# Second attention of a two-layer mLSTM/linear-attention and MoE block: engine programs re-ordered, expert results added into the output by scatters

## The edit

It does five things, and DVE, ACT, PE and POOL each get a new written order for the second attention's loop.

1. The rows of batch j+1 are centred in iteration j, just behind `attended(j-1)`, and their transposes stand before the scores of j on PE. The scores of batch j are made in iteration j (before: j+1), the normalised rows of j-1 in j (before: j-2 in j), so the loop has 10 iterations instead of 11.
2. `normed` on DVE makes only -mean/deviation (128x2); the normalised rows themselves are made on ACT by two activations of 128x256 with scale and bias.
3. `choose` also takes the gap of its group, ACT its exponential (`ratios`), which travels as a third word with each scattered row (1036 bytes for a row instead of 1032). The three weight operations after the loop are gone.
4. The totals (16 products) follow the last group's ranks on PE, in the same PSUM bank; `slots` of the last group comes after them.
5. POOL scatters one batch in each iteration from j = 4 on, in two halves around `squared_roots`. SP writes each finished batch of `x_all` to `y_sum` in HBM (256 KB each). In the experts DVE makes each row's weight from the third word (six operations of 128x1 instead of two) and multiplies the result by it (one more operation of 128x256); POOL's scatter adds into `y_sum` and waits for the one before to have landed. The whole output block is gone: SP and ACT each copy half of `y_sum` (1 MB) from HBM to the output.

```diff
@@ second attention: POOL's loop
-                    for j in range(ENDS + 1):
-                        if j < B:
-                            keys(j)
-                        if 2 <= j <= B + 1:
-                            low_part(j - 2)
-                        if j % 2 == 0 and j // 2 + 1 < NQT:
-                            roots(j // 2 + 1)
-                        if j in (5, 6):
-                            scatter(j - 5)
...
-                    for b in range(5, B):
-                        scatter(b)
+                    keys(0)
+                    for j in range(ENDS):
+                        if j % 2 == 1 and (j + 1) // 2 < NQT:
+                            roots((j + 1) // 2)
+                        s0 = 2 * (j - 4) if j >= 4 else None
+                        if s0 is not None:
+                            scatter(s0 // 2, 0)
+                        if 1 <= j <= B:
+                            squared_roots(j - 1)
+                        if s0 is not None:
+                            scatter(s0 // 2, 1)
+                        if j + 1 < B:
+                            keys(j + 1)
+                        if 1 <= j <= B:
+                            low_part(j - 1)
+                    for b in range(ENDS - 4, B):
+                        scatter(b, 0)
+                        scatter(b, 1)
@@ ACT
+                    def normed(b):
+                        act.wait_ge(nm_ready, b + 1)
...
+                            last = act.activation(xs[:, b % 2, t], x_all[:, i], ACT.Identity, bias=nmr[:, i:i + 1], scale=rr[:, i:i + 1])
@@ ACT's loop
+                        if j < B:
+                            query_squares(j)
+                        if j + 2 < B:
+                            key_exponents(j + 2)
+                        if j + 1 < B:
+                            query_exponents(j + 1)
+                        if 1 <= j <= B:
+                            normed(j - 1)
+                        if j + 1 < B:
+                            key_powers(j + 1)
+                        if 1 <= j <= B:
+                            copied(j - 1)
+                            high_part(j - 1)
+                        if j in chosen_in:
+                            ratios(chosen_in[j])
@@ PE's loop
+                    queries(0)
                     for j in range(ENDS):
+                        if j + 1 < B:
+                            queries(j + 1)
                         if j < B:
+                            scores(j)
                         if 1 <= j <= B:
+                            transposed(j - 1)
                         if j in chosen_in:
                             rank(chosen_in[j])
+                        if j < B:
+                            attended(j)
+                        if 1 <= j <= B:
+                            logits(j - 1)
@@ DVE
                     def normed(b):
+                        n = tiles_of(b)
                         dve.wait_ge(r2_ready, b + 1)
+                        dve.scalar_tensor_tensor(nmr[:, n], mv[:, n, 0], -1.0, rr[:, n], ALU.mult, ALU.mult).then_inc(nm_ready, 1)
@@ DVE's loop (new)
+                        if j < B:
+                            queries(j)
+                        if 1 <= j <= B:
+                            attended(j - 1)
+                        if j + 1 < B:
+                            centred(j + 1)
+                        if j < B:
+                            query_powers(j)
+                        if j + 1 < B:
+                            keys(j + 1)
+                        if 1 <= j <= B:
+                            normed(j - 1)
                         if j % 2 == 0 and j // 2 + 1 < NQT:
                             first_stats(j // 2 + 1)
+                        if j in chosen_in:
                             choose(chosen_in[j])
                         if j < B:
+                            weights(j)
                         if j in chosen_in:
                             slots(chosen_in[j])
@@ experts: DVE, POOL, and the copy to the output
+                        chain(dve.tensor_tensor(ys[:, i % NY], yp[:, i % 2, D:2 * D], ys[:, i % NY], ALU.add))
+                        dve.tensor_scalar(ys[:, i % NY], ys[:, i % NY], w, None, ALU.mult).then_inc(ys_ready, 1)
...
                     def store(i):
                         pool.wait_ge(ys_ready, i + 1)
-                        pool.indirect_dma_start(y_buf[:, :], bass.IndirectOffsetOnAxis(ap=y_at[:, i % NA:i % NA + 1], axis=0),
-                                                ys[:, i % NY], None).then_inc(y_out[i % NY], 16)
+                        if i:
+                            pool.wait_ge(y_added, 16 * i)
+                        pool.indirect_dma_start(y_sum[:, :], bass.IndirectOffsetOnAxis(ap=y_at[:, i % NA:i % NA + 1], axis=0),
+                                                ys[:, i % NY], None, compute_op=ALU.add).then_inc(y_added, 16)
...
+            def copy_out(eng, k):
+                eng.wait_ge(y_added, 16 * NBLK)
+                eng.dma_start(out[k * HT:(k + 1) * HT, :].rearrange("(a r) d -> a (r d)", a=P),
+                              y_sum[BLK + k * HT:BLK + (k + 1) * HT, :].rearrange("(a r) d -> a (r d)", a=P)).then_inc(stored[k], 16)
```

More of the change, by code:

```diff
@@ L44 @@
 RS = T + BLK
-META = 2
+META = 3
 PW = 2 * D + 2 * META
@@ L1043, in program @@
         space = Space(aux, wstage[:, :], region)
-        wgt = [space.cut(P, NT) for _ in range(2)]
         block_e = space.cut(P, NBLK, dt=I32)
@@ L1096, in program @@
             slot = space.cut(P, 2, NT, dt=I32)
-            m1, m2, gap, e2, g1 = (space.cut(P, NT) for _ in range(5))
+            m1, m2, gap = (space.cut(P, NT) for _ in range(3))
             meta = space.cut(P, META, NT)
@@ new lines, in scores @@
+                    def scores(b):
+                        q = pq.rearrange("p (c t) -> p c t", c=NC)
+                        kk = pk[:, b % 2].rearrange("p (c t) -> p c t", c=NC)
+                        pe.wait_ge(pq_ready, b + 1)
+                        pe.wait_ge(pk_ready, b + 1)
+                        if b:
+                            pe.wait_ge(w_ready, b)
+                        for cc in range(NC):
+                            pe.matmul(sps[:, 0:S], kk[:, cc, 0:P], q[:, cc, :], start=(cc == 0), stop=(cc == NC - 1))
+                        for cc in range(NC):
+                            last = pe.matmul(sps[:, S:SW], kk[:, cc, P:S], q[:, cc, P:S], start=(cc == 0), stop=(cc == NC - 1))
+                        last.then_inc(s_ready, 1)
@@ L1448, in _ @@
                     first_stats(0)
+                    centred(0)
                     keys(0)
@@ L1515, in program @@
             ys = space.cut(P, NY, D, pool=0)
-            side = space.cut(P, NA, pool=0)
+            second, ratio, share, gate_w = (space.cut(P, NA, pool=0) for _ in range(4))
             y_at = space.cut(P, NA, dt=I32, pool=0)
```

319 lines of the change are left out of this document (133 added, 186 removed).

## What the kernel has to compute

```python
def _L1_xattn_ref(query, key, value):          # query = layernorm(x), key = value = ctx
    q, k = phi(query), phi(key)                 # phi(x) = (elu(x) + 1) ** 5
    scores = jnp.einsum('btc,bsc->bts', q, k) * decay      # decay: causal, nearly 1
    scale = scores.sum(axis=-1) + EPS
    return jnp.einsum('bts,bsc->btc', scores, value) / scale[..., None]

def _L1_ffn_ref(x, Wg, bg, W1, b1, W2, b2):    # x = layernorm(x); 8 experts, 2 for each row
    gate_probs = softmax(x @ Wg + bg)
    topk_probs, topk_idx = top_k(gate_probs, 2); topk_probs /= sum(topk_probs)
    y_e = gelu(x @ W1[e] + b1[e]) @ W2[e] + b2[e]
    return sum of the two experts' y_e, weighted by topk_probs
x = x + _L1_xattn_ref(_layernorm(x), ctx, ctx)
x = x + _L1_ffn_ref(_layernorm(x), ...)
```

## Where the time went without the edit

| | us |
|---|---|
| median of 3 runs | 644.94 (642.57 to 645.04) |
| the profiled execution, its own time | 644.34 |
| its span, first to last instruction | 642.6 |
| second attention and routing | 249.8 to about 391.6 |
| experts, first product to last landing | 396.7 to about 617.4 |
| output | 617.4 to 642.6 |

### Profiler output for the unedited kernel

The page is one execution under the profiler, slowest core; times in us unless marked ns, Lnnn a source line. Parts: engine busy times, 40 slices in busy tenths (PEclk is TensorE's granted clock), DMA queues, the critical chain, the costliest instruction groups (busy, mean ns, idle before and its releaser), DMA issues. The chain is left out here.

```text
span 642.6 us, 13513 instructions
## 1 busy us (share of the span) xinstructions
PE 480.6 (75%) x4367; PEld 361.3 (56%) x4429; DVE 390.0 (61%) x1071; ACT 293.7 (46%) x720; POOL 327.7 (51%) x429
## 2 busy tenths in 40 slices
PE   1969999985788784365657313999999999999910
PEld 1836776652454452254545203888888888888710
DVE  3434688998888984577677532544555555555427
ACT  0235586746799885554432001544444443343300
POOL 3519698855888786242455760344333344344410
PEclk9989999979899998777667555999999999999975
DMA  8824442210233231110110225111111111110039
GB/s 270 124 76 159 157 153 84 92 57 12 87 100 96 68 100 35 33 34 17 42 49 34 74 99 173 43 45 48 47 51 50 52 52 51 51 52 27 26 108 309
DMA packets 51012, 52.04 MB, mean 81 GB/s; under 512 B 21792, under 2 KB 39456, under 8 KB 50816
## 3 DMA queue, kind: packets, MB, share of 16 engines
q1 hardware_dynamic: 43168, 36.93, 19.6%
q0 software_dynamic: 3408, 9.34, 4.1%
q10 hardware_dynamic: 4368, 4.90, 2.2%
HBM read 38.54 MB, written 12.62 MB: 80 GB/s over the span
## 5 line engine op out<-in xcount | busy, mean ns | idle before, releaser
L1653 ACT ACTIVATE region<-ehp,aux 128x128 f32<-128x128 f32 x312 | 88.8, 368 | 117.4 <-PE ehp L1596 113.9
L1668 POOL CAST vaug<-region 128x512 bf16<-128x512 f32 x78 | 48.1, 616 | 138.2 <-ACT region L1653 138.2
L1596 PE MATMUL ehp<-aux,w1hi 128*128 128x128 bf16 x1248 | 110.1, 220 | 0.9 <-DVE aux L1698 0.5
L1596 PE MATMUL ehp<-aux,w1lo 128*128 128x128 bf16 x624 | 107.8, 220 | 0.0
L1596 PEld LDWEIGHTS ehp<-aux,w1hi 128*128 x1248 | 98.3, 99 | 5.8 <-DVE aux L1698 0.7
L1609 PE MATMUL eyp<-w2pair,vaug 128*128 x275 | 93.3, 379 | 0.0
L1612 PE MATMUL eyp<-w2pair,vaug 128*128 x312 | 78.7, 273 | 1.9
L1712 DVE TENSOR_TENSOR aux<-eyp,wstage 128x256 f32<-128x256 f32 x39 | 16.6, 425 | 74.6 <-PE eyp L1609 74.6
L1596 PEld LDWEIGHTS ehp<-aux,w1lo 128*128 x624 | 61.5, 99 | 0.0
L1705 DVE TENSOR_TENSOR vaug<-region,vaug 128x512 bf16<-128x512 f32 x78 | 50.2, 683 | 1.8 <-POOL vaug L1668 1.8
L771 ACT ACTIVATE w2pair<-argp,w2pair 128x128 f32<-128x128 f32 x128 | 36.3, 369 | 24.8 <-PE argp L593 24.6
(11 more groups left out here) (268 smaller groups left out, 1075.2 us busy)
## 6 DMA issues: line engine op xcount, KB each, us to landing
wstage<-in_wall SPq DMA_DIRECT2D x64, 256.0 KB, 2.6
aux<-row_buf SPq DMA_DIRECT2D x39, 129.0 KB, 2.1
x_all<-in_x SPq DMA_DIRECT2D x4, 512.0 KB, 9.5
w2pair<-in_ctxT ACTq DMA_DIRECT2D x2, 1024.0 KB, 12.1
vaug<-in_ctx SPq DMA_DIRECT2D x16, 128.0 KB, 4.0
aux<-in_ctxT SPq DMA_DIRECT2D x8, 256.0 KB, 2.7
out_x<-x_all SPq DMA_DIRECT2D x8, 256.0 KB, 4.4
w2pair<-in_w1T SPq DMA_DIRECT2D x2, 512.0 KB, 4.4
```

The costliest lines, as they stand in the source:

```text
L1596: last = pe.matmul(hp[:, j % 2, f, :], w1(cc * NF + f, part), xT[:, j % 2, cc, xpart, :], start=(cc == 0 and n == 0), stop=(cc == NC - 1 a ...
L1653: last = act.activation(hf[:, j % 2, f * BLK:(f + 1) * BLK], hp[:, j % 2, f, :], ACT.Gelu, bias=b1T[:, bass.ds(e * NF + f, 1)])
L1668: pool.tensor_copy(hhi[:, j % 3, n], hf[:, j % 2, n]).then_inc(hi_done, 1)
```

## Expected

The prediction took the second attention to be a chain of waits with no engine busy. From 644.34 us it took off 27.6 for the attention and 8.3 net for experts and output: 608.4, rounded 608.5, range 597 to 621.

## Measured

Change in run time: -4.3%.

| | kernel before | changed kernel |
|---|---|---|
| median, us | 644.99 (4 runs, 642.57 to 646.11) | 616.49 (4 runs, 615.73 to 618.31) |
| ratio | | 0.9567, 95% interval 0.9532 to 0.9602 |
| the profiled execution: its time, its span | 644.34, 642.6 | 618.31, 616.6 |

The change saves 4.3%, 28.5 us. The forecast was 608.5 us with a range of 597 to 621: the result is inside the range and 8 us above the forecast, just outside the stretch of 603 to 615 that was given 64%.

A forecast was written before the change was run, and what follows sets the result against it.

The forecast's parts named there:

- Period: Second attention's loop: weights of successive batches 9.8 us apart instead of 11.95, bounds 9.4 and 11.
- the chain of 9.4 and the choice's 0.3: Attention loop: one batch's steps and three handoffs sum to 9.40 us; the choice of experts costs some 0.3 more.
- Rival 2: Attention loop: POOL sets the period at 11 us and the end comes 3 us later, total 620; chance 12%.
- First weights: Start of the second attention: first weights come 3 us earlier, between 0 and 4, since first rows aren't centred behind keys.
- End of the block: Last weights' wait ends at 332.3, POOL's last scatter is issued at 358.0, experts' first load at 364.9 instead of 392.50.
- the clearing of the tails: End of the attention block: SP's clearing, 3.8 us and its landing, ends near 356 and is hidden.
- the 6.99 us: End of the attention block: DVE's wait before the first operation on the totals; if it returns, it is hidden.
- 608.07 + 4 x 3.3 + 0.3: End of the experts: four adds from issue at 608.07, landing after 3.3 us each, end at 621.6; 4.2 us lost.
- Rival 1: Experts: adds slower than a block's 5.66 us hold every block, 660 us at 7 us an add; chance 5%.
- Output: After the experts: the 25.2 us output goes; copying 2.10 MB in HBM takes 12.7 us, bounds 7.2 and 17.3.
- 4: Rival, attention loop: PE's chain still waits for centring, the period stays near 12, total 624; chance 5%.
- 3: Rival, experts and output: adds land at 2.4 us and the copy runs at load speed, total 599.4; chance 14%.

The follow-up runs named there:

- e6: The changed kernel with DVE's operation on the next batch's keys moved from before to behind the weights; 618.24 us, ratio 0.9660 to the kernel before.
- e5: The changed kernel run again unchanged, as control of its group; 614.62 us, ratio 0.9597 to the kernel before.
- e4: The changed kernel with the totals as one product of 128 columns and a sum on DVE instead of 16 products; 614.78 us, ratio 0.9575.
- e12: The changed kernel with key exponents later, the keys' product on DVE, and low halves zeroed instead of POOL's subtraction; 615.97 us, ratio 0.9610.
- e3: The changed kernel with x written to the output, results added there and no copy at the end; 607.42 us, ratio 0.9448.
- e7: The changed kernel with POOL's roots moved ahead of both halves of the scatter; 617.80 us, ratio 0.9653 to the kernel before.

## Review

### Why the prediction was right, and where it was off

**Period.** The step that failed is "POOL holds DVE up at times: I add 0.1 to 0.2, together 9.8 us", which is about 1 us over seven periods. It was mis-sized: in the changed kernel's trace lengthened DVE operations take 4.7 us of the seven periods and waits for POOL's roots 2.0. Without both, 66.5 / 7 = 9.5 us are left a period, near the chain of 9.4 and the choice's 0.3. That this agrees so well is in part luck: the chain was added up from PE's rows at the half clock, and the mean granted clock of the periods was 0.71. Rival 2 had POOL's length in mind. That is the smaller part here (the waits for roots, which grow to 9.5 us in e6); the larger is that some DVE operations beside a product on POOL don't end before it. The lengthened operations stood in the trace of before as well, 1.35 us for one at L1380 where two of them can take 0.74 together; a sum of operations at their usual durations doesn't hold them. As a rule the Trainium skill states just this, on the page from which the prediction quoted only the other side: "SBUF — State Buffer", section SBUF: two separate sides, has DVE and GpSimd share one pair of ports as an exclusive lock, taken by a DVE operation in a two-port mode, or with two SBUF inputs against a GpSimd one that reads SBUF, and says "the other fully blocks". By that rule, the traces agree: 1.15 us in place of 0.19 at L1481, with its two inputs in SBUF. Of the descriptors, which the prediction weighed, little is seen: POOL's scatters in the loop and behind it took 0.98 us in the median, 1.67 at most, and the 12 at the end went out as before.

**First weights** 3 us earlier: 2.9 measured, and again in e5 (11.9 us from the roots to the first weights in both). No row had priced it, so the size was a lucky guess.

**End of the block.** The last roots ended 6.3 us behind the last weights (forecast 6.1), and three batches took 16 us. From the last scatter to the first load it took 7.5 us where 6.9 were forecast. Together 33.6 us against 32.6, right within 1 us. The prediction had the clearing of the tails end near 356, hidden. That was wrong in its time: DVE waited 6.0 us for the ranks and totals, SP took 7.38 us for its four clearings instead of 3.77, and SP was through at 372.1, level with POOL at 371.8. It cost little because POOL was just as late. In e4, which starts them earlier, the first load comes 6.4 us behind POOL's last scatter instead of 7.5, and the total changed by nothing that can be told. That the 6.99 us would return and be hidden was right as long as the loop was no faster (e12).

**Experts.** No DVE cost: right, a block takes 5.53 us instead of 5.50, 1.1 us over all and 0.6 more up to the first. An add's landing was taken as 3.3 us, the middle of 2.4 and 4.3; it is 3.8, POOL's 1.57 us included, and from a landing to the start of the next add 0.7 us more pass, three times. The step "608.07 + 4 x 3.3 + 0.3" failed by these two: 4 x 3.83 + 3 x 0.73 is 17.5 us, 4.0 more, about half from the landings and half from the starts. Rival 1 needed 5.66 us for each add; they stand 4.5 apart, so it was 1.1 us away.

**Output.** 12.7 us forecast, 8.8 measured. The rate that was taken counted each byte twice at the rate of loads; the copy moved 2.10 MB in 8.8 us, 238 GB/s counted once, with nothing else running. Why the copy is that fast wasn't tried. That the error of this term hid two thirds of the error of the experts is luck: net gain of both 6.5 us where 8.3 was forecast. e3 shows that the whole stage can go.

**Rivals.** 1 and 4 fell at once. 2 named POOL as what sets the period and gave 11 us; the measured 10.46 lies between it and the forecast, and what the forecast had too small was POOL's hold on DVE, late roots and held operations together. 3 was half right: the copy took 8.8 us where load speed gave 7.2, the adds did not land in 2.4.

### What to carry to other kernels

Two engines that hold each other up, as DVE and POOL do here, are one resource: before adding up a chain of DVE operations at their usual length, look for the longest of each kind in the trace, for what POOL ran beside them, and for how long DVE waited for POOL. A loop can lose as much by late roots (e6, 9.5 us) as by held operations. A held operation costs nothing where a wait follows that it only fills (e12). A stage that only moves a result from where it was summed to where it belongs can often be dropped by summing it there (e3, 8 to 10 us), and a wait that is hidden now has its price when the cover gets shorter (e12), so cheap fixes such as one wide product for 16 narrow ones are worth making anyway. When two engines take turns, try a new order as a whole: single steps moved across a wait cost 4 us each here (e6, e7).

### What was not expected of the hardware

- A DVE operation of 0.16 to 0.19 us with two inputs from on-chip memory takes 1.13 to 1.15 when it meets a product on POOL, and ends with it; operations beside the same products that read what PE wrote keep their length. Between 262 and 352 us the sum is 5.4 us, 0.3 once the products are gone (e12).
- An adding scatter of 128 rows of 1 KB takes POOL 1.57 us instead of 0.98 to 0.99 and lands 3.8 us after its start instead of 2.4 to 2.5. Rows left out by a bound cost POOL nothing.
- Products of 128x128 weights with 8 columns took PE 0.29 us each on average at the granted clock of 0.50 (e4 against the changed kernel), while the trace shows their starts 26 ns apart.
- SP's four clearings of 132 KB took 3.77 us before, 7.38 in the changed kernel, 10.08 in e4 and 3.98 in e12, with the same work in each. The cause is open.
